# Third feed-forward: rows and hidden columns quantised as separate spans, residual one step later, constant added to the rows on GpSimd, two sets of factors and of lifted columns

### Which function is being tuned?

```python
def block_quant(v, m_bits, bk):          # bk = 32, m_bits = 3
    vb = v.reshape(*lead, K // bk, bk)
    amax = jnp.max(jnp.abs(vb), axis=-1, keepdims=True)
    e = jnp.floor(jnp.log2(jnp.maximum(amax, 2.0 ** -126)))
    scale = jnp.exp2(e - m_bits)
    return (jnp.round(vb / scale) * scale).reshape(v.shape)

def _L2_ffn_ref(x, w_fc, b_fc, w_proj, b_proj):   # 128 -> 512 -> 128
    h = block_quant(x) @ block_quant(w_fc).T + b_fc
    h = jax.nn.gelu(h, approximate=False)
    return block_quant(h) @ block_quant(w_proj).T + b_proj
...
x = x + jnp.tanh(g_xattn[2]) * xattn2(layernorm(x), ctx_1024, ...)
x = x + jnp.tanh(g_ffn[2]) * _L2_ffn_ref(layernorm(x), ...)
x = x + jnp.tanh(g_xattn[3]) * xattn3(layernorm(x), ctx_1024, ...)
```

### Which lines change?

The subtraction on POOL is split: the 256 columns of the rows first, then 512 hidden columns twice, each with its own signal (`q_ready` counts three per step). For pairs above 1 the addition of the constant to the rows goes from DVE to POOL; DVE adds it to the 1024 hidden columns alone. The factors and the lifted columns alternate between two buffers by step. DVE's residual takes a pair's two tiles in one instruction, in the step after the one in which PE made the output, and the outputs alternate between two PSUM banks. PE puts the rows' transposes and their product ahead of the hidden ones, and one bias product of 256 columns stands for two of 128. ACT normalises the next pair's rows before it copies the hidden transposes. The mean and variance follow the later residual. Two semaphores of early loads are merged into one.

```diff
+        lifted2 = [q_r, big[:, 1024:1024 + QMAX]]
...
-        outputs = bank(1, 3)[:, P:(1 + NS) * P].rearrange("p (s d) -> p s d", s=NS)
+        def factors(c, span):
+            return q_s[:, 1 + c % 2, span.start // Q32:span.stop // Q32]
+
+        def two_outputs(i):
+            return bank(i % 2, 3)[:, P:(1 + NS) * P].rearrange("p (s d) -> p s d", s=NS)
+
+        outputs = two_outputs(1)
...
@@ -822,21 +829,29 @@
                     return
                 if c > IT:
                     keep_clock(6 * (c - IT))
-                for s in range(NS):
-                    if px is not None:
+                if px is not None:
+                    pe.wait_ge(q_ready[0], 3 * (c - 1) + 1)
+                    turn_quantised(0, px % 2 * QW)
+                    for s in range(NS):
                         if h is not None:
                             pe.wait_ge(hid_ready[s], h + 1)
                         lift_bias(s)
+                    for s in range(NS):
+                        pe.wait_ge(xnT_ready[s], IT * FFN2 + px + 1)
+                        nc.tensor.matmul(bank(s, 1), xqT[s], wT[:, 0, :], start=False, stop=True, skip_group_check=True).then_inc(h_psum[s], 1)
                     if ph is not None:
-                        pe.wait_ge(x_done[s], IT * FFN2 + ph)
-                        nc.tensor.matmul(bank(s, 3)[:, P:2 * P], ones_b[0:3, :], bias3[:, F2:F2 + D], start=True, stop=False, skip_group_check=True)
-                if px is not None and ph is not None:
-                    keep_clock(2)
-                pe.wait_ge(q_ready[0], c)
-                if px is not None:
-                    turn_quantised(0, px % 2 * QW)
+                        keep_clock(2)
+                if ph is not None:
+                    if ph < 2:
+                        for s in range(NS):
+                            pe.wait_ge(x_done[s], IT * FFN2)
+                    else:
+                        pe.wait_ge(x_done[NS - 1], IT * FFN2 + ph - 1)
+                    nc.tensor.matmul(two_outputs(ph), ones_b[0:3, :], bias3[:, F2:F2 + D].unsqueeze(1).broadcast_to([3, NS, D]), start=True, stop=False,
+                                     skip_group_check=True)
                 if ph is not None:
                     for s in range(NS):
+                        pe.wait_ge(q_ready[0], 3 * (c - 1) + 2 + s)
                         turn_hidden(s, bank_b(s, 0)[:, P:P + F2])
                 if c == IT + 2:
                     pe.wait_ge(xn_ready[1], IT * ATTENTION_STAGE[3] + 1)
@@ -846,15 +861,11 @@
                     nc.tensor.transpose(bank(0, 2)[:, 0:P], xn[0][:, :], ident).then_inc(xnT_psum[0], 1)
                     pe.wait_ge(hid_ready[0], IT)
                     nc.tensor.matmul(bank(0, 1)[:, 0:P], wk[3][:, :], ctxT[:, 0:P], start=True, stop=True)
-                if px is not None:
-                    for s in range(NS):
-                        pe.wait_ge(xnT_ready[s], IT * FFN2 + px + 1)
-                        nc.tensor.matmul(bank(s, 1), xqT[s], wT[:, 0, :], start=False, stop=True, skip_group_check=True).then_inc(h_psum[s], 1)
                 if ph is not None:
                     for s in range(NS):
                         pe.wait_ge(hqT_ready[s], ph + 1)
                         for n in range(4):
-                            last = nc.tensor.matmul(bank(s, 3)[:, P:2 * P], hqT[s][:, n * P:(n + 1) * P], wT[:, 1, n * P:(n + 1) * P],
+                            last = nc.tensor.matmul(two_outputs(ph)[:, s, :], hqT[s][:, n * P:(n + 1) * P], wT[:, 1, n * P:(n + 1) * P],
                                                     start=False, stop=(n == 3), skip_group_check=True)
                         last.then_inc(y_ready[s], 1)
                 if px is not None and ph is not None:
...
@@ -942,7 +953,9 @@
 
             def rows2(x):
                 act.wait_ge(norm_set, 1 if x < IT // 2 else 2)
-                if x > 1:
+                if x > 3:
+                    act.wait_ge(q_ready[0], 3 * (x - 2) + 1)
+                elif x > 1:
                     act.wait_ge(quotients[0], x - 1)
                 for s in range(NS):
                     t, side = x * NS + s, x % 2 * QW
@@ -1129,13 +1142,13 @@
                     return
                 if px is not None:
                     empty_quantised(FFN2, px)
+                if c + 1 < IT:
+                    rows2(c + 1)
                 if ph is not None:
                     empty_hidden(ph, [bank_b(s, 0)[:, P:P + F2] for s in range(NS)])
                 if c == IT + 2:
                     act.wait_ge(xnT_psum[1], IT * ATTENTION_STAGE[3] + 1)
                     nc.scalar.activation(xnT[1][:, :], bank(0, 2)[:, P:2 * P], ACT.Copy).then_inc(xnT_ready[1], 1)
-                if c + 1 < IT:
-                    rows2(c + 1)
                 if px is not None:
                     act.wait_ge(quotients[0], c + 1)
                     hidden2(px)
...
@@ -1233,21 +1246,36 @@
 
             def lower_blocks(c, x, h, px, ph):
                 if x is not None or h is not None:
-                    span = both_sides(x, h)
                     pool.wait_ge(quotients[0], c + 1)
-                    if x is None:
-                        pool.wait_ge(hqT_psum[NS - 1], h)
-                    elif x > 1:
-                        pool.wait_ge(h_psum[NS - 1], x)
-                    over_blocks(q_out[:, span], q_r[:, span], q_s[:, 1, span.start // Q32:span.stop // Q32], Q32, ALU.subtract).then_inc(q_ready[0], 1)
+                if x is not None:
+                    rows = slice(0, XW) if x % 2 == 0 else slice(QW, QW + XW)
+                    if x > 1:
+                        over_blocks(lifted2[c % 2][:, rows], q_in[:, rows], factors(c, rows), Q32, ALU.add).then_inc(rows_lifted, 1)
+                        pool.wait_ge(rows_lifted, x - 1)
+                        pool.wait_ge(h_psum[NS - 1], x - 1)
+                    lower(c, rows).then_inc(q_ready[0], 1 if h is not None else 1 + NS)
+                if h is not None:
+                    for s in range(NS):
+                        if h > 0:
+                            pool.wait_ge(hqT_psum[s], h)
+                        lower(c, slice(XW + s * F2, XW + (s + 1) * F2)).then_inc(q_ready[0], 1 if x is not None or s > 0 else 2)
                 if c >= IT:
                     normal_rows(3, c - IT)
-                if ph is not None and ph % 2 == 1:
-                    pool.wait_ge(mv_ready[0], IT * FFN2 + ph + 1)
-                    nc.gpsimd.tensor_tensor(four(rstd_all[:, :], ph), four(mv_all[:, :].rearrange("p (t c) -> p c t", c=2)[:, 1, :], ph),
-                                            neg_half.broadcast_to([P, 2 * NS]), ALU.pow).then_inc(rstd_ready[0], 2)
-                    pool.wait_ge(rstd_ready[0], IT * FFN2 + ph + 1)
-                    pool.sem_inc(rstd_ready[1], 2)
+                if ph is not None and ph > 2:
+                    if ph < IT - 2 and ph % 2 == 1:
+                        pair_rstd(ph - 2)
+                    if ph >= IT - 2:
+                        pair_rstd(2 * ph - IT + 1)
+
+            def lower(c, span):
+                return over_blocks(q_out[:, span], lifted2[c % 2][:, span], factors(c, span), Q32, ALU.subtract)
+
+            def pair_rstd(i):
+                pool.wait_ge(mv_ready[0], IT * FFN2 + i + 1)
+                nc.gpsimd.tensor_tensor(four(rstd_all[:, :], i), four(mv_all[:, :].rearrange("p (t c) -> p c t", c=2)[:, 1, :], i),
+                                        neg_half.broadcast_to([P, 2 * NS]), ALU.pow).then_inc(rstd_ready[0], 2)
+                pool.wait_ge(rstd_ready[0], IT * FFN2 + i + 1)
+                pool.sem_inc(rstd_ready[1], 2)
 
...
+            def residual_pair(k, i, y, gain):
+                xt = x_sb[:, i * NS * D:(i + 1) * NS * D].rearrange("p (s d) -> p s d", s=NS)
+                for s in range(NS):
+                    dve.wait_ge(y_ready[s], IT * k + i + 1)
+                v.scalar_tensor_tensor(xt, y, gain, xt, ALU.mult, ALU.add).then_inc(x_done[NS - 1], 1)
...
                     dve.wait_ge(hid_ready[NS - 1], h + 1)
                 if x is not None or h is not None:
                     link = counted(quant_step[0], BLOCK_WEIGHT_STEPS + BLOCK_STEPS * c)
-                    src, e, m = q_in[:, span], q_s[:, 0, blk], q_s[:, 1, blk]
+                    src, e, m = q_in[:, span], q_s[:, 0, blk], factors(c, span)
                     link(v.tensor_reduce(e, blocks(src, Q32), AX.X, ALU.max, apply_absolute_value=True))
-                    if ph is not None and ph > 0 and ph % 2 == 0:
-                        pair_measured(ph - 1)
+                    if ph is not None and 2 < ph < IT - 2 and ph % 2 == 1:
+                        pair_measured(ph - 2)
                     link(v.tensor_scalar(e.bitcast(I32), e.bitcast(I32), EXPONENT, None, ALU.bitwise_and))
-                    if c > 0:
-                        dve.wait_ge(q_ready[0], c)
+                    if c > 1:
```

(57 more changed lines are left out.)

### What did one profiled run look like?

How to read it: one execution, slowest core, us unless ns; L and a number is a source line. 1 busy time by engine, 2 the same in 40 slices (tenths; PEclk the granted TensorE clock), 3 DMA queues, 4 the chain that set the end, 5 groups by cost and what they waited for, 6 DMA issues and landing times.

```text
span 1073.0 us, 30156 instructions
## 1 busy us (share of the span) xinstructions
PE 893.7 (83%) x11553; PEld 707.1 (66%) x11571; DVE 883.5 (82%) x2296; ACT 687.2 (64%) x1794; POOL 521.6 (49%) x612
## 2 busy tenths in 40 slices
PE   8999999999999953899769999988899999343443
PEld 5888889988887831476548888733478888122222
DVE  5999988878899973357569999889878888899997
ACT  5888864367777720354548888866578888555553
POOL 5444402254367677213188888155633331355553
PEclk9999999999999966799989999978899999566655
DMA  8760000000000011556111111000000000000000
GB/s 219 183 246 3 2 2 2 2 2 2 3 19 28 27 43 48 152 166 187 59 36 35 31 33 29 2 1 1 1 2 3 2 3 2 1 10 15 15 16 24
DMA packets 60526, 44.42 MB, mean 41 GB/s; under 512 B 15196, under 2 KB 55781, under 8 KB 59366
## 3 DMA queue, kind: packets, MB, share of 16 engines
q1 hardware_dynamic: 55718, 34.09, 10.9%
q0 software_dynamic: 4096, 8.34, 2.7%
q10 hardware_dynamic: 576, 0.13, 0.1%
HBM read 23.73 MB, written 18.87 MB: 40 GB/s over the span
## 4 chain that ended last, share of the span: by engine, by line
PE 58%; DVE 19%; POOL 11%; issue 9%; DMA 1%; ACT 1%; SPq 1%; DVEq 0%; POOLq 0%; ACTq 0%
PE ps L706 8%; PE ps L747 8%; PE ps L674 6%; PE ps L586 4%; PE ps L720 3%; PE ps L692 3%; POOL big L1201 3%; PE ps L791 3%; PE ps L782 3%; PE ps L783 3%; POOL q_out L1231 2%; PE ps L640 2%; PE ps L596 2%; PE ps L653 2%; PE ps L655 2%
## 5 line engine op out<-in xcount | busy, mean ns | idle before, releaser
L1869 DVE TENSOR_REDUCE rowmax<-ps 128x16 f32<-128x1024 f32 x128 | 155.7, 1217 | 34.0 <-PE ps L674 33.1
L1875 DVE TENSOR_TENSOR sm<-ps,rowmax 128x512 f32<-128x512 f32 x256 | 164.9, 686 | 3.4
L1037 ACT ACTIVATE pr<-ps 128x512 f32<-128x512 f32 x256 | 139.1, 596 | 25.1 <-PE ps L747 20.8
L747 PE MATMUL ps<-cst,sm 128*128 128x128 f32 x1024 | 136.5, 275 | 8.0 <-DVE sm L1875 7.6
L706 PE MATMUL ps<-vbd,pr 128*64 128x18 f32 x4096 | 140.1, 211 | 0.5 <-ACT pr L1037 0.5
L706 PEld LDWEIGHTS ps<-vbd,pr 128*64 128x64 f32 x4096 | 134.0, 138 | 1.3 <-ACT pr L1037 1.3
L1319 POOL TENSOR_SCALAR xn<-x_sb,mv_all,rstd_all 128x128 f32<-128x128 f32 x122 | 97.4, 799 | 72.5 <-PE ps L640 66.5
L747 PEld LDWEIGHTS ps<-cst,sm 128*128 128x128 f32 x1024 | 114.1, 141 | 15.8 <-issue 11.9
L938 ACT ACTIVATE qbd<-ps,bqp,cst 128x128 f32<-128x128 f32 x256 | 104.9, 464 | 5.9 <-PE ps L655 2.0
L974 ACT ACTIVATE vbd<-ps 64x128 f32<-64x128 f32 x256 | 71.1, 278 | 35.1 <-PE ps L692 26.5
L1201 POOL DMA_INDIRECT big<-expert_out,row_g x64 | 68.3, 1067 | 38.6 <-DMA expert_out<-xn_all 22.9
(11 more groups left out here) (296 smaller groups left out, 2383.7 us busy)
## 6 DMA issues: line engine op xcount, KB each, us to landing
slots<-hT SPq DMA_DIRECT2D x8, 1024.0 KB, 11.9
sm<-slots SPq DMA_DIRECT2D x32, 256.0 KB, 3.2
expert_out<-xn_all SPq DMA_DIRECT2D x16, 256.0 KB, 2.9
ew<-in_L_ffn_w SPq DMA_DIRECT2D x24, 128.0 KB, 2.6
out<-x_sb SPq DMA_DIRECT2D x32, 64.0 KB, 1.5
slots<-xn_all,row_s POOLq DMA_INDIRECT x64
big<-expert_out,row_g POOLq DMA_INDIRECT x64, 2.7
x_sb<-in_x SPq DMA_DIRECT2D x1, 512.0 KB, 4.7
```

The source lines that it names most:

```text
L747: last = nc.tensor.transpose(turned[b][:, r * P:(r + 1) * P], sm[x][:, c:c + P], ident)
L1037: nc.scalar.activation(pr[y][:, b, :], turned[b], ACT.Exp, scale=SCALE).then_inc(p_ready[y], 1)
L1869: v.tensor_reduce(row3, sc, AX.X, ALU.max).then_inc(rowmax_ready[x], 1)
L1875: v.tensor_tensor(sm[x][:, :].rearrange("p (r g k) -> p r g k", r=RG, k=S)[:, part], sc[:, part], row3[:, part].unsqueeze(3).broadcast_to( ...
```

### How long did it take before?

| what | value |
|---|---|
| time, median of 3 runs (lowest to highest) | 1075.37 us (1074.72 to 1076.54) |
| time of the profiled execution; its span | 1074.92 us; 1073.0 us |
| busy in the span: PE, DVE, ACT, POOL | 893.7, 883.5, 687.2, 521.6 us |
| DVE's additions of the constant in this stage | x18, first start 690.3, last start 772.8 us; 1280 columns x14, 256 x2, 1024 x2 |
| POOL's subtractions in this stage | x18, shortest 615 ns (256 columns), median 2343 ns |
| granted TensorE clock in the three fortieths of the span from 697 to 778 us | 0.7, 0.8, 0.8 |

### What was expected?

DVE was taken to bound the third feed-forward at 5.17 us a step. Over 14 steps 3.7 + 2.8 + 1.9 = 8.4 us at most, 5 to 6 expected, gave 1070.0 us, range 1066.5 to 1074.5.

### What happened to the run time?

Slower: a run takes 0.86% more time than it did.

The changed kernel takes 1090.2 us (median of 12 executions, 1076.73 to 1095.35) against 1075.44 us (14 executions, 1072.54 to 1077.66): slower, ratio 1.0086 with the interval 1.0054 to 1.0117. The median covers all 12 executions and the ratio leaves the four longest out, so the difference of the medians is larger than the ratio says. The profiled execution took 1086.97 us, 12.05 more than the one of before.

A forecast was written before the change was run, and what follows sets the result against it.

The forecast's parts named there:

- The step that failed: TensorE in the third feed-forward: rows reach PE about 1 us earlier, which was said not to count.
- That DVE sets the pace: Third feed-forward: DVE's work fills nearly all of a 5.17 us step; the gelu ends 0.48 us before the next reduction.
- The reference step: Third feed-forward: one step of 5.17 us, from one reduction to the next, taken as the pace.
- The savings: DVE, third feed-forward: addition 0.27 us and residual 0.2 us less per step, 1.9 us idle gone; 8.4 us at most.
- GpSimd's 3.3 us: GpSimd's work per step in the third feed-forward grows from 2344 ns to about 3.3 us, 3.7 us with hand-overs.
- The way to the other side: Third feed-forward: GpSimd, transpose, copy, gelu, reduction exceed 5.2 us a step; about 1078 us; slower by over 0.2% had 0.09.
- GpSimd's chain: Third feed-forward: GpSimd, transpose, copy, gelu, reduction; becomes the pace above 5.2 us a step if semaphore hand-overs cost more.

### Why was the prediction wrong?

**The step that failed, and the main cause: the new order on TensorE.** The prediction said of TensorE (PE) only that the rows reach it about 1 us earlier, "which does not count"; it put the new order of PE's work at nothing. That order is the main cause of the loss. PE now does the rows' transposes, their product with the first weight (the lift products), two filler products (they feed no result and are there to keep PE's clock up) and a bias product before it turns, that is transposes, the hidden columns. Twice a step PE's next products then depend on a copy by ACT. When the clock is at 0.50, PE needs 6.49 us for such a step and is busy for 6.01 to 6.24 us of it. DVE's reduction then waits mostly 1.8 to 2.0 us for the gelu, 19.7 us in all against 1.1 before, and in the profiled execution the stage grows by 12.01 us. With the old order back, and all the rest of the change kept, the kernel took 1075.18 us instead of 1090.2, the time of the kernel before. The new order in the kernel before took 1098.56 us, but there GpSimd's one subtraction also had to wait for PE (29.8 us in the stage), so that number is not the order's alone.

**Why the low clock lasts.** This is shown in part only. Before, PE was busy without a pause in its burst, and the clock came back. Windows of 1 us before the change (length, busy us of PE, of its weight loads, of DVE, ACT and POOL, then the granted clock):

```profile
704.00:705.00 1.00, 1.00 (x9) 0.72 (x8) 0.39 (x2) 1.00 (x3) 0.35 (x1) 0.50 0.00 0
705.00:706.00 1.00, 1.00 (x6) 0.30 (x3) 0.83 (x3) 1.00 (x3) 1.00 (x1) 0.50 0.00 0
706.00:707.00 1.00, 1.00 (x6) 0.39 (x6) 0.93 (x5) 0.08 (x1) 1.00 (x1) 0.88 0.00 0
```

With the change, in a step at the low clock:

```profile
710.00:711.00 1.00, 1.00 (x9) 0.73 (x9) 0.82 (x4) 0.00 (x0) 0.92 (x2) 0.50 0.00 0
711.00:712.00 1.00, 0.74 (x8) 0.47 (x6) 0.18 (x2) 0.99 (x3) 1.00 (x2) 0.50 0.00 0
712.00:713.00 1.00, 0.78 (x8) 0.58 (x8) 0.00 (x0) 1.00 (x3) 1.00 (x2) 0.50 0.00 0
...
773.00:774.00 1.00, 0.78 (x5) 0.45 (x4) 0.23 (x1) 0.67 (x2) 1.00 (x2) 0.50 0.00 0
774.00:775.00 1.00, 1.00 (x6) 0.37 (x5) 1.00 (x1) 0.45 (x2) 1.00 (x2) 0.89 0.00 0
```

PE is 0.74 and 0.78 busy around the wait for the copy of the hidden transposes, and the clock stays at 0.50 from 697 to 733 us. With two of the filler products moved into that wait the mean clock over 700 to 775 us rose from 0.57 to 0.82 and the kernel took 1078.96 us. Yet at 774 us the clock rose right behind such a wait, so the wait alone does not hold it down. The Trainium skill, "TensorE: Matmul & The Clock Gate", Part 1, "What's actually happening", says that the throttled state is the default and that activity releases it. The trace of the kernel before agrees: the clock was 0.50 while PE stood still from 699 to 700 us, and it rose at 706 us, when PE had worked without a break since 701. What brought the clock back at 733 us in the changed kernel is not settled. The share of low clock differs from one execution to the next: the quickest, 1076.73 us, had a mean granted clock of 0.900, the longest, 1095.35 us, one of 0.870.

**That DVE sets the pace** was right for the kernel before, with 67.8 of 75 us busy (700 to 775), and for the changed one only at full clock. The prediction took the clock as given.

**The reference step was a poor one.** It took one step of 5.17 us as the pace. The 13 steps from 700.91 to 766.04 us average 5.01 us, so a new step of 4.6 to 4.8 us would have gained 2.9 to 5.7 us over 14 steps. By the prediction's own 5.17 us it would have been 5.2 to 8.0; it said 5 to 6.

**The savings were sized rightly, and were paid back by a cost that the prediction left out.** DVE's addition fell by 0.27 us and the residual from two of 0.346 to one of 0.478, which saves 0.21 us. But with the old order on PE these 0.48 us a step moved the kernel's time by nothing (ratio 0.9999, steps of 4.95 us against 4.97). DVE's small operation on the factors (40 columns) grew from 0.185 to 0.433 us and the one on the variances from 0.171 to 0.540 us every second step: 0.25 + 0.18 = 0.43 us a step. Where they are long they start while GpSimd is still in its last subtraction and end when it ends. The prediction added GpSimd's 3.3 us correctly and asked only whether the results come late, not what DVE tries to run beside them. With the old order on PE and DVE adding the constant to the rows again, the small operations were back at 0.184 and 0.170 us, and the kernel took 1074.1 us, ratio 0.9987 (0.9977 to 0.9997), with steps of 4.82 us.

**The way to the other side was misnamed.** The prediction saw a slower kernel only through GpSimd's chain, at 1078 us. With the old order on PE and GpSimd's chain as long as in the change there was no loss (1075.18 us). With the new order kept and DVE doing the rows' addition, so a shorter chain, the steps at low clock stayed at 6.49 us, yet the kernel took 1080.6 us, 9.6 less than with the whole change. In its profiled execution the clock came back at 726 us and stayed. So where the rows' addition is done has a part in the loss, through how long the clock stays low; how is open.

**Fillers.** They were meant to keep the clock up, and at the low clock they were on the path: the changed kernel without its four fillers a step took 1077.22 us, with steps of 5.09 us, though the mean clock in the stage was 0.52. Taking away either the new order (1075.18 us) or the fillers takes away most of the loss, and so does a higher clock (0.82, 1078.96 us): in the changed kernel it takes all three together.

### What carries over to other kernels?

Work out an in-order TensorE step at both clock levels before its order is changed: a step that fits at 2.4 GHz can become the pace at 1.2 GHz, as here with 6.49 us against 4.6 to 4.9 at full clock. A wait for another engine's copy inside the burst may help to keep it there. Put independent products, filler or not, into the waits for copies, as the old order did with the hidden transposes. When work moves from VectorE to GpSimd, look at which small VectorE operations will start before GpSimd ends, for they can cost as much as was moved.

### What did the runs show of the hardware?

- The clock at 0.50 cost little where PE's step was short: 5.09 us a step in the changed kernel without fillers, against 4.97 in the kernel before (mean clock 0.88 over the same steps).
- A VectorE operation of 0.18 us on 40 columns took 0.70 us, to the end of GpSimd's subtraction. The Trainium skill, "SBUF — State Buffer", "SBUF: two separate sides", says that the port pair the two engines share is an exclusive lock: a GpSimd instruction and a DVE instruction in a two-port mode, or one with two inputs in SBUF, do not share it, and whichever starts first has it for its whole length. The subtraction agrees, though no run shows in which mode the small operation was. GpSimd's power on 4 columns does not: in the kernel before it spans 742.79 to 743.80 us, and DVE's addition, with two inputs in SBUF, started at 743.05 and took its usual 1.49 us. There the measurement decides, with the reserve that spans on GpSimd are rough.
- The changed kernel's time spreads over 18.62 us (1076.73 to 1095.35), that of the one before over 5.12 us.
